# One opening stage for a four-layer gated model: loads in order of need, own half of the mask by arithmetic, layer 1's attention vectors inside layer 0

## The edit

One `opening_stage` takes the place of the two loading stages and of the norm. Its loads are issued by two engines in the order in which they are wanted; the tanh of the gates comes last. Only the four tiles of the sequence are normalised and turned into the mask, in one operation of 2048 columns; the core's own half is the sum of the two halves, each times the core's share (0 or 1), in place of a load of its own. The last row is copied from the mask inside the chip's memory, by eight small DMAs of the next stage. Layer 0's `wa` is built in the opening. Layer 1's is built in layer 0's rounds, one chunk of one vector in each head (`deep_vector`). The attention stage does eight search slots ahead of layer 0 in place of twelve; the four others fall to the latent stage. The attention's input tiles are now allocated before the opening and live to the end of the attention (`GraphInputs`), and the tiles of the threshold search's similarities are freed when the opening ends.

```diff
+class GraphInputs:
...
+        self.vectors = (self.scores[:, 0, 0:2, :], self.heads_out[:, 0:2, :])
+        self.product = self.heads_out[:, 2:4, :]
...
+        self.RESTS = 16 * 6
+    def load(self, act, l, ready, w):
+        act.dma_start((self.w0, self.w1)[l][:], w[f"W{l}"]).then_inc(ready, 16)
+        for k, name in enumerate(("a_self", "a_neigh")):
+            act.dma_start(self.vectors[l][:, k, :], w[f"{name}{l}"].partition_broadcast(P)).then_inc(ready, 16)
+
+    def load_rest(self, sp, w):
+        for tile, source in ((self.feats0[:], w["ctxT"]), (self.select[:], w["head_select"]),
+                             (self.diagonal[:], w["head_diagonal"]), (self.ones[:], w["head_ones"]),
+                             (self.bvec[:, 0, :], w["b0"].partition_broadcast(P)),
+                             (self.bvec[:, 1, :], w["b1"].partition_broadcast(P))):
+            sp.dma_start(tile, source).then_inc(self.rest, 16)
...
+def opening_stage(nc, x_res, x_last, ident, share, gates, rows, inputs, search, thresholds, psum, w):
...
+            @block.sync
+            def _(sp):
+                sp.dma_start(ident[:], w["ident"]).then_inc(ident_in, 16)
+                search.load(sp, 0)
+                sp.dma_start(rows[:, 0:NT, :], w["x"].rearrange("(t p) d -> p t d", p=P)).then_inc(rows_in, 16)
+                search.load(sp, 1)
+                thresholds.load(sp, graph, w)
+                inputs.load_rest(sp, w)
+                sp.dma_start(x_res, w["x_own"].rearrange("(t p) d -> p t d", p=P)).then_inc(x_in, 16)
+                sp.dma_start(x_last, w["x"][N - 1:N, :]).then_inc(x_in, 16)
+                sp.wait_ge(x_in, 32)
+            @block.gpsimd
+            def _(pool):
+                pool.wait_ge(ident_in, 16)
+                search.start_pool(pool)
+            @block.tensor
+            def _(pe):
+                thresholds.similarities(pe, graph, psum)
+            @block.scalar
+            def _(act):
+                inputs.load(act, 0, inputs.first, w)
+                act.dma_start(share[:], w["share"].partition_broadcast(P)).then_inc(share_in, 16)
+                search.take_absolute(act, 0)
+                search.take_high(act, 0)
+                search.stack_part(act, 0, 0)
+                search.stack_part(act, 1, 0)
+                act.wait_ge(var_ready, 1)
+                nc.scalar.activation(sd[:], ve[:], ACT.Sqrt).then_inc(sd_ready, 1)
+                act.dma_start(gates[:, 0:4], w["g_xattn"].partition_broadcast(P)).then_inc(gates_in, 16)
+                act.dma_start(gates[:, 4:8], w["g_ffn"].partition_broadcast(P)).then_inc(gates_in, 16)
+                inputs.load(act, 1, inputs.second, w)
+                search.take_absolute(act, 1)
+                thresholds.copy(act, graph, psum)
+                act.wait_ge(gates_in, 32)
+                nc.scalar.activation(gates[:], gates[:], ACT.Tanh)
+            @block.vector
+            def _(dve):
+                chain = Chain(dve, own)
+                dve.wait_ge(ident_in, 16)
+                search.start_dve(dve)
+                dve.wait_ge(rows_in, 16)
+                for t in range(NT):
+                    last = nc.vector.bn_stats(raw[:, t, :], rows[:, t, :])
+                chain.done(last)
+                for t in range(NT):
+                    last = nc.vector.bn_aggr(mv[:, t, :], raw[:, t, :])
+                chain.done(last)
+                nc.vector.tensor_scalar(ve[:], mv[:, :, 1], 1e-5, None, ALU.add).then_inc(var_ready, 1)
+                dve.wait_ge(sd_ready, 1)
+                chain.done(nc.vector.reciprocal(r0[:], sd[:]))
+                chain.done(nc.vector.tensor_tensor(r1[:], r0[:], r0[:], ALU.mult))
+                chain.done(nc.vector.tensor_tensor(r1[:], r1[:], ve[:], ALU.mult))
+                chain.done(nc.vector.tensor_scalar(r1[:], r1[:], -0.5, 1.5, ALU.mult, ALU.add))
+                chain.done(nc.vector.tensor_tensor(r1[:], r1[:], r0[:], ALU.mult))
+                for t in range(NT):
+                    nc.vector.tensor_scalar(rows[:, t, :], rows[:, t, :], mv[:, t, 0:1], r1[:, t:t + 1],
+                                            ALU.subtract, ALU.mult).then_inc(rows_ready, 1)
+                dve.wait_ge(rows_ready, NT)
+                nc.vector.tensor_scalar(rows[:, 0:NT], rows[:, 0:NT], 1.0, -MASK_VAL,
+                                        ALU.subtract, ALU.mult).then_inc(mask_ready, 1)
+                dve.wait_ge(share_in, 16)
+                dve.wait_ge(mask_ready, 1)
+                nc.vector.tensor_scalar(rows[:, NT:NT + OT], rows[:, 0:OT], share[:, 0:1], None,
+                                        ALU.mult).then_inc(mask_ready, 1)
+                dve.wait_ge(mask_ready, 2)
+                nc.vector.scalar_tensor_tensor(rows[:, NT:NT + OT], rows[:, OT:NT], share[:, 1:2], rows[:, NT:NT + OT],
+                                               ALU.mult, ALU.add).then_inc(mask_ready, 1)
+                dve.wait_ge(inputs.first, 48)
+                for k in range(2):
+                    nc.vector.tensor_tensor(product[:, k, :], inputs.w0[:], inputs.vectors[0][:, k, :],
+                                            ALU.mult).then_inc(product_ready, 1)
+                for k in range(2):
+                    dve.wait_ge(product_ready, k + 1)
+                    nc.vector.tensor_reduce(inputs.wa[:, 0:1, k, :], inputs.by_head(product[:, k:k + 1, :]),
+                                            AX.X, ALU.add).then_inc(wa_ready, 1)
+                dve.wait_ge(wa_ready, 2)
+                dve.wait_ge(mask_ready, 3)
...
-    WA_STEPS = 8
-    RING = 3
+    RING = GraphInputs.RING
     TILES = (NT, OT)
-    FIRST_SLOTS, ROUND_SLOTS = 12, ((1, 1), (1, 1))
+    FIRST_SLOTS, ROUND_SLOTS = 8, ((1, 1), (1, 1))
...
-                sp.dma_start(w0[:], w["W0"]).then_inc(weights, 16)
-                sp.dma_start(w1[:], w["W1"]).then_inc(weights, 16)
-                for l in range(2):
-                    for k, name in enumerate(("a_self", "a_neigh")):
-                        sp.dma_start(avec[:, l, k, :], w[f"{name}{l}"].partition_broadcast(P)).then_inc(weights, 16)
-                    sp.dma_start(bvec[:, l, :], w[f"b{l}"].partition_broadcast(P)).then_inc(weights, 16)
-                sp.dma_start(feats0[:], w["ctxT"]).then_inc(weights, 16)
-                sp.dma_start(diagonal[:], w["head_diagonal"]).then_inc(weights, 16)
-                sp.dma_start(ones[:], w["head_ones"]).then_inc(weights, 16)
-                sp.dma_start(select[:], w["head_select"]).then_inc(weights, 16)
+                for h in range(H):
+                    sp.dma_start(mask[h:h + 1, NT + OT, :], mask[P - 1:P, NT - 1, :]).then_inc(last_mask, 16)
                 search.slots(search.sp_slot, sp, SLOTS)
...
-                pe.wait_ge(wa_ready, WA_STEPS)
-                pe.wait_ge(weights, 16 * LOADS)
+                pe.wait_ge(inputs.rest, inputs.RESTS)
...
                         pe.wait_ge(h_copied, PAIRS)
+                        pe.wait_ge(deep_ready, 2 * DC)
...
                 search.slots(search.dve_slot, dve, FIRST_SLOTS)
-                dve.wait_ge(weights, 16 * LOADS)
-                own = Chain(dve, wa_ready)
-                for l, weight, at in ((0, w0[:].unsqueeze(1), slice(0, 1)), (1, w1[:], slice(1, 1 + DC))):
-                    chunks = at.stop - at.start
-                    for k in range(2):
-                        own.done(nc.vector.tensor_tensor(
-                            prod[:, 0:chunks], weight, avec[:, l, k, :].unsqueeze(1).broadcast_to([P, chunks, HF]),
-                            ALU.mult))
-                        own.done(nc.vector.tensor_reduce(wa[:, at, k, :],
-                                                         prod[:, 0:chunks].rearrange("p c (h o) -> p c h o", o=FO),
-                                                         AX.X, ALU.add))
-                nc.vector.tensor_scalar(mask[:], mask[:], -1.0, 1.0, ALU.mult, ALU.add).then_inc(mask_ready, 1)
-                dve.wait_ge(mask_ready, 1)
-                nc.vector.tensor_scalar(mask[:], mask[:], MASK_VAL, None, ALU.mult).then_inc(mask_ready, 1)
-                dve.wait_ge(mask_ready, 2)
+                dve.wait_ge(inputs.rest, inputs.RESTS)
...
+                    def deep_vector(n):
+                        k, c = n // DC, n % DC
+                        if n == 0:
+                            dve.wait_ge(inputs.second, 48)
+                        wait(dve, deep_ready, n - 1)
+                        nc.vector.tensor_tensor(inputs.product[:, n % 2, :], w1[:, c, :], inputs.vectors[1][:, k, :],
+                                                ALU.mult).then_inc(deep_product, 1)
+                        dve.wait_ge(deep_product, n + 1)
+                        nc.vector.tensor_reduce(wa[:, 1 + c:2 + c, k, :], inputs.by_head(inputs.product[:, n % 2:n % 2 + 1, :]),
+                                                AX.X, ALU.add).then_inc(deep_ready, 1)
                     if l == 1:
```

(95 more changed lines are left out.)

## The program it belongs to

```python
x = x + tanh(g_xattn[0]) * gat(ctx, adj=layernorm(x))     # touched
x = x + tanh(g_ffn[0]) * broadcast_ffn(layernorm(x))
x = x + tanh(g_xattn[1]) * latent_attention(layernorm(x), ctx)
x = x + tanh(g_ffn[1]) * quantised_ffn(layernorm(x))       # weights: search for block scales, 16 shrinks
x = x + tanh(g_xattn[2]) * grouped_attention(layernorm(x), ctx)
x = x + tanh(g_ffn[2]) * experts(layernorm(x))
x = x + tanh(g_xattn[3]) * learned_graph(ctx, layernorm(x)) # thresholds: 153rd largest similarity of a row
x = x + tanh(g_ffn[3]) * gelu_ffn(layernorm(x))

def gat_layer(x, adj, W, a_self, a_neigh, b):              # 8 heads of 64, twice; out = next x
    feat = einsum('nf,hfo->hno', x, W)
    e = (feat . a_self)[:, :, None] + (feat . a_neigh)[:, None, :]
    e = leaky_relu(e, 0.2) + MASK_VAL * (1 - adj)          # MASK_VAL = -1e10
    out = softmax(e) @ feat + b
    return elu(out as rows of 512)
```

## The kernel as it stood

| | |
|---|---|
| time, median of 3 runs | 1376.63 us (1372.39 to 1380.13) |
| the profiled execution's own time | 1370.15 us |
| its span on the slowest core | 1368.4 us |
| spans of the eight cores | 1344.3 to 1368.4 us |
| busy TensorE, VectorE | 939.8, 936.0 us |
| busy ScalarE, GpSimd | 639.1, 436.8 us |
| moved by DMA | 79.91 MB, mean 58 GB/s |

### One profiled run, no edit

One profiled execution on the slowest core, in us unless ns is written; L12 is line 12 of the kernel. 1 busy time (PEld: TensorE's weight loads), 2 busy tenths in 40 slices (PEclk: granted clock), 3 DMA queues, 4 the chain that ended last, 5 costly groups with the idle time before them and its releaser, 6 DMA issues. The chain is left out here.

```text
span 1368.4 us, 15695 instructions; the slowest of 8 cores (1344.3 to 1368.4 us)
## 1 busy us (share of the span) xinstructions
PE 939.8 (69%) x5224; PEld 471.4 (34%) x5224; DVE 936.0 (68%) x1500; ACT 639.1 (47%) x1225; POOL 436.8 (32%) x376
## 2 busy tenths in 40 slices
PE   1558787975456577766998677889344868567557
PEld 0223334342222122223632234445234633245224
DVE  4556665367686699999487668677597877449630
ACT  2347753463564366656287445433023338524122
POOL 3502221120543255437262422100072049425100
PEclk9757996898667799887599789999856979878769
DMA  5600100001542011117610100000330024233100
GB/s 136 141 0 0 30 2 16 16 1 31 178 154 61 31 32 31 32 31 254 215 39 17 39 16 1 0 1 0 101 145 1 1 77 144 68 124 101 41 10 16
DMA packets 25537, 79.91 MB, mean 58 GB/s; under 512 B 4177, under 2 KB 5842, under 8 KB 20978
## 3 DMA queue, kind: packets, MB, share of 16 engines
q1 hardware_dynamic: 20338, 70.52, 16.2%
q10 hardware_dynamic: 5120, 8.39, 2.7%
HBM read 69.98 MB, written 0.52 MB: 52 GB/s over the span
## 5 line engine op out<-in xcount | busy, mean ns | idle before, releaser
L282 POOL TENSOR_SCALAR ss_below<-ss_unit 128x1024 uint8<-128x1024 f32 x256 | 288.9, 1129 | 542.8 <-PE psum L308 471.9
L305 PE MATMUL psum<-ss_stack,ss_minus 128*64 128x512 f16 x1024 | 245.9, 442 | 140.2 <-ACT ss_error L352 106.0
L388 DVE TENSOR_REDUCE ss_errors<-ss_error 128x16 f32<-128x1024 f32 x256 | 299.1, 1211 | 52.8 <-ACT ss_error L352 47.9
L352 ACT ACTIVATE ss_error<-psum 128x512 f32<-128x512 f32 x512 | 273.9, 608 | 74.8 <-PE psum L308 46.3
L308 PE MATMUL psum<-ss_below,ss_add 128*64 128x512 fp8e4 x1024 | 243.1, 435 | 0.0
L305 PEld LDWEIGHTS psum<-ss_stack,ss_minus 128*64 128x64 f16 x1024 | 72.4, 120 | 300.1 <-issue 231.7
L308 PEld LDWEIGHTS psum<-ss_below,ss_add 128*64 128x64 bf16 x1024 | 75.9, 123 | 35.0 <-issue 22.3
L600 PE MATMUL psum<-gat_probs_t,gat_feat 128*64 128x512 f32 (+1 forms) x128 | 51.1, 549 | 13.4 <-ACT gat_sum_t L684 13.4
L1663 POOL TENSOR_SCALAR qw_clipped<-qw_level 128x2048 bf16<-128x2048 int8 x8 | 21.0, 2628 | 116.4 <-DVE qw_level L1685 116.3
L1716 PE MATMUL psum<-ident,qw_w 128*128 128x128 f32 x128 | 26.0, 386 | 46.1 <-DVE qw_w L1638 19.4
L767 DVE COPY gat_probs_t<-psum 128x512 f32<-128x512 f32 (+1 forms) x32 | 17.8, 556 | 55.5 <-PE psum L588 55.5
(11 more groups left out here) (410 smaller groups left out, 1927.9 us busy)
## 6 DMA issues: line engine op xcount, KB each, us to landing
ss_w<-in_w_quantised SPq DMA_DIRECT2D x16, 512.0 KB, 4.3
ss_stack<-ss_halves ACTq DMA_DIRECT2D x64, 128.0 KB, 2.4
bf_whole<-in_d_w SPq DMA_DIRECT2D x8, 1024.0 KB, 7.3
qw_w<-in_w_quantised SPq DMA_DIRECT2D x8, 1024.0 KB, 15.2
lw_wq<-in_Wq SPq DMA_DIRECT2D x4, 1024.0 KB, 6.9
out_weights<-in_Wo SPq DMA_DIRECT2D x4, 1024.0 KB, 6.6
s_whole<-in_W0g SPq DMA_DIRECT2D x4, 1024.0 KB, 5.7
s_whole<-in_W1g SPq DMA_DIRECT2D x16, 256.0 KB, 2.6
```

The costliest lines, as they stand in the source:

```text
L282: self.nc.gpsimd.tensor_scalar(self.below[:, n % self.RING, :], self.unit[:, g % self.UNITS, :], -1.0 / (FIRST + s), QMAX, ALU.mult, ALU.a ...
L305: nc.tensor.matmul(acc[half(row), :], self.minus[:], self.stack[:, g % self.UNITS, row, at], start=True, stop=False)
L352: self.nc.scalar.activation(self.error[:, n % self.ERRORS, k * 512:(k + 1) * 512], self.psum[:, self.bank_of[2 * n + k], :], ACT.Square, b ...
L388: nc.vector.tensor_reduce(self.errors[:, g % 2, :, s], self.blocks(self.error[:, n % self.ERRORS, :]), AX.X, ALU.add).then_inc(self.summed, 1)
```

## On the chip

New time over old: 0.9874, so faster.

| | before | after |
|---|---|---|
| time, median | 1376.7 us | 1360.91 us (1357.05 to 1363.23) |
| ratio | | 0.9874, interval 0.9833 to 0.9916 |
| span of the profiled execution, slowest core | 1368.4 us | 1355.3 us |
| mean span of the eight cores | 1358.7 us | 1346.0 us |
| busy TensorE, VectorE | 939.8, 936.0 us | 931.6, 930.0 us |

A forecast was written before the change was run, and what follows sets the result against it. Until layer 0, engines were taken to overlap only in part: small stages and a norm in sequence, then VectorE holding up the layer. 1376.6 - 6 (opening) - 23 (self copy) + 5 (slots) + 4 (vectors) = 1357 us; 1347 to 1367, 8 times in 10.

The forecast's parts named there:

- the earlier start of layer 0: Graph attention: the self copy, on which all that follows in layer 0 hangs, comes sooner; 6 us and 23 us less.
- 6 in the opening: Opening: loads queued about from kernel start let it end at 36 us, not 41.8; 6 us less.
- 23 in the attention stage: Attention stage: with eight slots and other work done earlier or put off, the self copy moves from 79.3 to 56.0 us.
- the 20 that had been estimated: Opening: the last similarity weights land near 20 us in place of 27.6, estimated from the bytes ahead of them.
- the chain from there to the end of the copy: Opening: from the last similarity weights' landing to the copy's end, 12.9 us before; counted towards the end at 36 us.
- Layer 1's vectors: Layer 0's rounds: sixteen operations of 0.7 us, 11 us, fit mostly in VectorE's gaps; counted as 4 us more.
- the price of the four moved slots: Latent stage: VectorE is busy nearly throughout, so four slots cost four times 1.2 us, 5 us more.
- The way to the other side: Whole kernel: the strongest adverse case, late opening, full vector cost and costly slots together, 1380 us.
- an opening that ends at 45 us: Adverse case, opening: its 6.2 MB land late and keep the stage open to 45 us; counted as 3 us more.
- vectors at full cost: Adverse case, layer 0's rounds: the deep vectors of layer 1 cost their full 11 us.
- 12 us for the slots: Adverse case, search slots: the moved slots and shifted group boundaries cost 12 us.

## Looking back

### Why the prediction was right, and what it had wrong

The kernel became 15.8 us faster by its medians (1376.7 to 1360.91 us, ratio 0.9874); 1357 us had been predicted, with 1347 to 1367 as the range.

**The main cause is the earlier start of layer 0, and it was read rightly.** At a mean over the eight cores the copy of the self scores, on which all of layer 0 hangs, came at 50.1 us in place of 75.4. The predicted gain was 29 us, 6 in the opening and 23 in the attention stage; 25.3 came. The copy of the similarities, near the end of the opening, starts 5.5 us sooner, and the way from it to the self copy fell from 39.4 to 19.6 us. That second part was sized on the slowest core, where it had been 40.8 us. Two parts of it have a run of their own: with layer 1's vectors put back ahead of layer 0 the self copy came 10.2 us later and the kernel took 1369.2 us, so 8.3 of the 15.8 us (8.8 of 12.7 by mean spans) hang on these vectors leaving the head; with twelve search slots ahead of layer 0 again that way was 4.1 us longer. The rest (layer 0's vectors and the mask done in the opening, the wait for the select load gone) and the opening itself are read from the traces and were not tried alone.

**The opening came out near its 6 us by two misses that cancel in part.** On the slowest cores it ended at 36.6 us in place of 41.8. The similarity weights landed at 18.5 us, sooner than the 20 that had been estimated; the chain from there to the end of the copy took 15.8 us and not 12.9, since ScalarE was issuing loads and taking magnitudes while the first products had been ready for 3 us.

**Layer 1's vectors, 11 us of VectorE's time, were to cost 4 us in layer 0's rounds, since VectorE waits in every round.** The trace shows 1.4 us more from the self copy to the end of both layers, and with the vectors taken out of the rounds that stretch shrank by 2 to 3 us. The reading that these waits take most of the work holds.

**The step that failed is the price of the four moved slots, counted as four times VectorE's 1.2 us, 5 us.** The rounds of the latent attention, one head each, took 18.9 us longer (184.9 to 203.8). Changing only the number of slots ahead of layer 0 from twelve to eight, in the old kernel, gave the same 204.0 us there and made it slower by 0.7% (1387.56 us). A slot is not only its VectorE time: the search runs in lockstep with the stages, and taking four slots from the front moves every later step four places. The build of the last search unit, which had ended just ahead of the latent attention's first maxima, moved into its second round; there ScalarE waited 3.6 us for it and TensorE 4.5 us behind ScalarE, the granted clock fell to 0.50 for 13.6 us, and that round took 15.6 us in place of 10.8. With the same slots in the stage but four more of them ahead of its rounds, the rounds took 183.7 us, the way to them 8.0 us more, and the kernel 1344.57 us. So the lockstep costs more than the count.

The 18.9 us lie in two places: 10.4 us in the first five of the fifteen rounds, where the build is, and 8.6 us in the last eight. Leaving the last four steps out gave back 6.4 us, all of it late, 1.6 us a step; the other 2 of the late ones are the shift of the steps before. How the 10.4 us divide between the waits for the build and the lower clock after it was not separated. An estimate bounds the clock's part: the time at the low clock in those five rounds grew from 9.4 to 18.8 us at a mean over the cores, and as these matmuls take up to twice as long at the low clock (3.78 against 1.98 us for the scores), the added 9.4 us can have cost at most about 4.7.

**That the sum came out close is luck: a second effect of the same shift, not foreseen, ran the other way.** In the latent weights 96 small products, with the search matmuls between them, take 26.4 us at the low clock and 14.0 at the high one. With twelve slots ahead of layer 0 they ran at the low clock on 13 of 16 cores in two kernels; with eight, on none of 48 cores in six. At a mean over the cores that gave the change 7.8 us. The balance: -25.3 at the head, +1.4 in the attention, -6.6 up to the latent attention, +18.9 in it, and -1.0 elsewhere, make, but for rounding, the -12.7 us of mean span, where the prediction had added up -20. With all of the change but twelve slots the kernel took 1354.93 us, which its interval does not tell from 1360.91: the move of the slots, as made, brought nothing.

What decides the clock of the products is open in part. On the 13 cores that ran them at the low clock TensorE had paused for 2.9 to 3.0 us shortly before, with 1.0 to 1.9 us of search matmuls in between; of the three others with twelve slots two had paused for 2.2 us, but one for 3.0. With eight slots it paused for 6.1 us on all 48 cores and the clock fell in the pause, but 8.6 us or more lay between the pause and the products on 40 of them, and the clock rose 3.7 to 4.2 us before the products began. With 4.9 us between them, on the other eight, it rose 0.4 us before, and the products still ran at the high clock. A kernel with a long pause straight ahead of the products was not tried.

**The way to the other side** was an opening that ends at 45 us, vectors at full cost and 12 us for the slots. Only the last came true, and more than true; the opening ended at 36.6 us on the slowest core, where 36 had been forecast.

### What to carry to other kernels

Where background work is dealt out in slots to a chain of stages, a slot that is moved shifts all that follow it: before pricing it, find the heavy steps (here the build of a unit, every sixteenth slot) and see which stage they fall into afterwards. Here it paid to do the moved slots before the stage started its rounds (8.0 us against 20.1), and not to let them run out at the end. And cut the traces at the same instructions in every stage on every core: a total that agrees with the forecast can hide one error of +14 us and another of -8.

### What the hardware showed unexpectedly

TensorE kept a granted clock of 0.50 through 26.4 us in which it was busy all the time, 10.0 of 10 us, with the small products and the search matmuls between them. On all thirteen cores on which this was seen the clock rose only 2.0 to 5.1 us after the last product. The same instructions kept 1.00 where they had begun at it. And cores of one execution differed in it: five of eight ran the products at the low clock, three at the high one, 12.4 us apart, with the same instructions.
